# A graph layer and a mixture of experts: the test of the largest degree moved ahead of the last tile's last slot

### What is the reference?

```python
def _sage_layer(h, edge_src, edge_dst, deg_inv, W_self, W_neigh, b):
    msg = h[edge_src]
    agg = jax.ops.segment_sum(msg, edge_dst, num_segments=h.shape[0])
    mean = agg * deg_inv[:, None]
    return h @ W_self + mean @ W_neigh + b
deg = jax.ops.segment_sum(jnp.ones_like(edge_dst, dtype=x.dtype), edge_dst, num_segments=N)
deg_inv = 1.0 / jnp.maximum(deg, 1.0)
h = jax.nn.relu(_sage_layer(x, edge_src, edge_dst, deg_inv, W_self0, W_neigh0, b0))
out = _sage_layer(h, edge_src, edge_dst, deg_inv, W_self1, W_neigh1, b1)
...
x = x + _L0_gnn_ref(_layernorm(x, axis=-1), src, dst, ...)
x = x + _L0_ffn_ref(_layernorm(x, axis=-1)[None], ...)[0]
```

### What was edited?

The largest degree and the flag are worked out by VectorE just before the last slot's part of its program (before the third low part of the last tile), and TensorE loads the flag and takes the branch before the nine matmuls of the last slot instead of after them. The register that was loaded there is used by the first layer's aggregations, where the flag was loaded a second time before. The instructions are otherwise the same.

```diff
--- before.py
+++ after.py
@@ -878,6 +878,9 @@
         t_free = sem("t_free")
         y_st = sem("y_st")
         s_deg = sem("s_deg")
+        s_big = sem("s_big")
+        s_drow = sem("s_drow")
+        over = {}
         TURNS = {9: 0, 12: 1, 14: 2}
         HIGHS = {10: 0, 13: 1, 15: 2}
         LOWS = {11: 0, 13: 1, 15: 2}
@@ -910,6 +913,27 @@
                 for k in range(NT):
                     mm = e.matmul(ps[:, 3 + c, 0:w], ones_, adj_[:, k, a:a + w], start=(k == 0), stop=(k == NT - 1))
                 mm.then_inc(s_deg, 1)
+
+        def largest_degree(e):
+
+            for c, (a, w) in enumerate(COLS):
+                e.wait_ge(s_deg, c + 1)
+                e.tensor_reduce(deg_max[:, c:c + 1], ps[0:1, 3 + c, 0:w], AX.X, ALU.max).then_inc(s_big, 1)
+            e.wait_ge(s_big, 3)
+            e.tensor_reduce(deg_max[:, 3:4], deg_max[:, 0:3], AX.X, ALU.max).then_inc(s_big, 1)
+            e.wait_ge(s_big, 4)
+            e.tensor_scalar(deg_max[:, 4:5], deg_max[:, 3:4], EXACT, None, ALU.is_ge).then_inc(s_big, 1)
+            e.wait_ge(s_big, 5)
+            e.tensor_copy(flagi[:, 1:2], deg_max[:, 4:5]).then_inc(s_big, 1)
+
+        def inexact_sums(e):
+
+            e.wait_ge(s_big, 6)
+            over["big"] = e.value_load(flagi[0:1, 1:2], min_val=0, max_val=1)
+            with e.If(over["big"]):
+                sums(e, ones[0:P, :], adj_f)
+            with e.Else():
+                e.sem_inc(s_deg, 3)
 
         @on("tensor")
         def _(e):
@@ -923,6 +947,8 @@
 
             def body(m, last):
                 for t in range(SLOTS):
+                    if last and t == SLOTS - 1:
+                        inexact_sums(e)
                     own, k = divmod(t, KT)
                     if k == 0:
                         e.wait_ge(w_ok[own], 2 * m + 2)
@@ -1050,6 +1076,8 @@
                         rest_slab(e, 1, w_ok[1], 2 * m + 1)
                     if t == KT and not last:
                         rest_slab(e, 0, w_ok[0], 2 * m + 3)
+                    if last and t == SLOTS - 1:
+                        largest_degree(e)
                     if t in LOWS:
                         low(m, LOWS[t])
                     if last and t == 10:
@@ -1074,29 +1102,8 @@
 
 
 
-        s_big = sem("s_big")
-        s_drow = sem("s_drow")
-
-        @on("tensor")
-        def _(e):
-            e.wait_ge(s_big, 6)
-            big = e.value_load(flagi[0:1, 1:2], min_val=0, max_val=1)
-            with e.If(big):
-                sums(e, ones[0:P, :], adj_f)
-            with e.Else():
-                e.sem_inc(s_deg, 3)
-
         @on("vector")
         def _(e):
-            for c, (a, w) in enumerate(COLS):
-                e.wait_ge(s_deg, c + 1)
-                e.tensor_reduce(deg_max[:, c:c + 1], ps[0:1, 3 + c, 0:w], AX.X, ALU.max).then_inc(s_big, 1)
-            e.wait_ge(s_big, 3)
-            e.tensor_reduce(deg_max[:, 3:4], deg_max[:, 0:3], AX.X, ALU.max).then_inc(s_big, 1)
-            e.wait_ge(s_big, 4)
-            e.tensor_scalar(deg_max[:, 4:5], deg_max[:, 3:4], EXACT, None, ALU.is_ge).then_inc(s_big, 1)
-            e.wait_ge(s_big, 5)
-            e.tensor_copy(flagi[:, 1:2], deg_max[:, 4:5]).then_inc(s_big, 1)
             e.wait_ge(s_deg, 6)
             for c, (a, w) in enumerate(COLS):
                 e.tensor_scalar(yT[:, a:a + w], ps[:, 3 + c, 0:w], 1.0, None, ALU.max).then_inc(s_drow, 1)
@@ -1226,7 +1233,7 @@
 
         @on("tensor")
         def _(e):
-            big = e.value_load(flagi[0:1, 1:2], min_val=0, max_val=1)
+            big = over["big"]
             e.wait_ge(t_free, 3 * KT + 1)
             aggregate(e, FIRST, held[0][:2], big, lambda c: e.wait_ge(s_drow, 6) if c == 2 else None, z2_full)
             e.wait_ge(own_out, 3 * KT + 3)
```

### What does the profiler show before the change?

How to read it: one execution, slowest core, us unless ns; L and a number is a source line. 1 busy time by engine, 2 the same in 40 slices (tenths; PEclk the granted TensorE clock), 3 DMA queues, 4 the chain that set the end, 5 groups by cost and what they waited for, 6 DMA issues and landing times.

```text
span 1114.5 us, 17998 instructions
## 1 busy us (share of the span) xinstructions
PE 1056.4 (95%) x6444; PEld 1008.8 (91%) x6444; DVE 621.9 (56%) x1090; ACT 427.9 (38%) x934; POOL 190.7 (17%) x192
## 2 busy tenths in 40 slices
PE   4999999999989999999999999999999579999995
PEld 3999999999989999999999999999999469999994
DVE  6668888888743354324333442274222468878883
ACT  5555444443311222112121112164223257767772
POOL 5500000000000002000200020002443124454432
PEclk9999999999989999999999999999999759999998
DMA  6322133213126651004300430176655087999981
GB/s 192 92 94 72 51 109 107 66 44 107 70 71 187 200 162 40 1 2 134 98 1 15 144 98 1 38 238 185 182 169 207 6 306 244 314 308 288 306 223 29
DMA packets 72793, 144.95 MB, mean 130 GB/s; under 512 B 12822, under 2 KB 51667, under 8 KB 68209
## 3 DMA queue, kind: packets, MB, share of 16 engines
q1 hardware_dynamic: 61041, 112.50, 31.6%
q0 software_dynamic: 10976, 30.74, 10.8%
q10 hardware_dynamic: 672, 0.32, 0.1%
HBM read 108.40 MB, written 42.96 MB: 136 GB/s over the span
## 4 chain that ended last, share of the span: by engine, by line
PE 87%; DVE 4%; issue 3%; PEld 2%; DMA 1%; ACT 1%; DVEq 1%; POOLq 0%; SPq 0%; ACTq 0%; POOL 0%; PEldq 0%
PE ps L1460 20%; PE ps L937 14%; PE ps L1532 10%; PE ps L2098 9%; PE ps L1191 9%; PE ps L1499 8%; PE ps L2119 6%; PE ps L809 4%; PE ps L2084 2%; PEld ps L733 2%; PE ps L905 1%; DVE key_hot L802 1%; DVE adj L816 1%; PE ps L1518 1%; PE ps L911 1%
## 5 line engine op out<-in xcount | busy, mean ns | idle before, releaser
L1422 POOL TENSOR_TENSOR s_rows<-s_rows,b1t 125x1368 f32<-125x1368 f32 (+3 forms) x9 | 23.7, 2652 | 579.5 <-DMA s_rows<-in_x 579.5
L816 DVE TENSOR_TENSOR adj<-ps,adj 125x250 f32 x212 | 88.0, 415 | 41.8 <-PE ps L809 33.6
L937 PE MATMUL ps<-h_lo,w_hi 128*128 128x418 f32 x336 | 108.6, 372 | 0.0
L937 PE MATMUL ps<-h_hi,w_hi 128*128 128x418 f32 x336 | 100.4, 380 | 0.0
L1499 PE MATMUL ps<-z_hi,adj 125*125 125x342 f32 (+1 forms) x300 | 95.0, 322 | 1.2 <-DVE s_rows L1731 1.2
L1499 PE MATMUL ps<-z_lo,adj 125*125 125x342 f32 (+1 forms) x300 | 94.4, 320 | 0.6 <-issue 0.6
L937 PE MATMUL ps<-h_hi,w_lo 128*128 128x418 f32 x336 | 93.5, 360 | 0.0
L2189 DVE TENSOR_TENSOR w_lo<-w_raw,w_hi 128x2048 fp32r<-128x2048 f32 x34 | 77.8, 2289 | 25.5 <-ACT w_hi L2144 22.0
L1191 PE MATMUL ps<-adj,y_hi 125*128 125x416 f32 (+1 forms) x240 | 86.6, 361 | 3.8 <-issue 3.4
L1191 PE MATMUL ps<-adj,y_lo 125*128 125x416 f32 (+1 forms) x240 | 86.2, 359 | 1.4 <-issue 1.4
L809 PE MATMUL ps<-key_hot,src_hot 125*125 125x250 bf16 x424 | 80.9, 272 | 3.3 <-DVE adj L816 3.0
(11 more groups left out here) (299 smaller groups left out, 2664.9 us busy)
## 6 DMA issues: line engine op xcount, KB each, us to landing
w_raw<-in_L_ffn_ew SPq DMA_DIRECT2D x34, 1024.0 KB, 8.0
xin<-in_x SPq DMA_DIRECT2D x10, 448.0 KB
t_d<-xn SPq DMA_DIRECT2D x10, 448.0 KB
base<-x_d POOLq DMA_DIRECT2D x10, 448.0 KB, 4.2
out<-base POOLq DMA_DIRECT2D x10, 448.0 KB, 3.4
y_d<-y_hi SPq DMA_DIRECT2D x7, 625.0 KB
y_d<-y_lo SPq DMA_DIRECT2D x7, 625.0 KB
self_d<-self SPq DMA_DIRECT2D x7, 625.0 KB
```

The source lines that it names most:

```text
L816: e.tensor_tensor(cols, ps[0:P, 5 + b % 2, 0:KW].rearrange("p (t w) -> p t w", t=NT), cols, ALU.add).then_inc(self.took, 1)
L937: mm = e.matmul(BANK(m, own, c), wt[:, own, k, :], ht[:, k, a:a + w], start=(k == 0 and p == 0), stop=(k == KT - 1 and p == 2))
L1422: e.tensor_tensor(cols, cols, b1t[:, 0:w].rearrange("p (a n) -> p a n", a=1).to_broadcast([P, n, w]), ALU.add).then_inc(s_x, 1)
```

### What were the times without the change?

| | before |
|---|---|
| time, median of 3 runs | 1116.31 us (1115.01 to 1117.41) |
| profiled execution | 1116.28 us |
| its span in the trace | 1114.5 us |
| TensorE (PE) busy | 1056.4 us, 95% |
| VectorE (DVE) busy | 621.9 us, 56% |
| ScalarE (ACT) busy | 427.9 us, 38% |
| share of TensorE in the chain that ended last | 87% |
| mean granted clock of TensorE | 0.976 |

### What happened to the run time?

About level: a run takes 0.37% less time than it did.

| | before | after |
|---|---|---|
| time, median of 20 runs each | 1119.23 us (1115.01 to 1130.3) | 1113.87 us (1110.56 to 1120.91) |
| ratio | | 0.9963, 95% interval 0.9946 to 0.9981 |
| profiled execution | 1116.28 us | 1114.81 us |
| its span in the trace | 1114.5 us | 1113.1 us |
| TensorE busy | 1056.4 us | 1054.3 us |

The kernel is faster by 0.37% (0.19 to 0.54%), which is 4.1 us (2.1 to 6.0) of 1119.23; the medians lie 5.4 us apart, inside that interval. The 20 runs of before spread far wider than the three that stood ahead of the prediction.

The account below looks back on a forecast made before the run. TensorE was taken as the bound, idle 3.36 us for the flag, with about 2.3 us lost to half clock behind. Less possible pauses and the reciprocals' limit, 3.6 to 4.5 us go, most likely 4.4: 1111.9 us, between 1109.8 and 1114.2.

Parts of the forecast that it names:

- The sum at the third block: First aggregation's third block: starts between 332.9 and 333.8 us instead of 337.4, so 3.6 to 4.5 us go, most likely 4.4.
- the half clock: Behind TensorE's idle time before the first aggregation: clock 0.50 over the first 120 matmuls, about 2.3 us lost.
- the next limit: VectorE, first maximum to last reciprocal: needs 9.86 us, now from 323.02, so the third block may start at 332.9.
- The room for load and branch: Ahead of the last slot and at the aggregation's branch: pauses of at most about 1.1 us each.
- The step on the clock: TensorE after the last slot: clock expected to stay at 2.4 GHz, as a 1.40 us pause left matmuls at 0.195 us.
- The step that failed: Rest of the program behind the third block: nothing there depends on an absolute time; no size given for a loss.

### Why the change made it faster, and where the prediction missed

**The main cause is the time of the flag.** The kernel is 0.37% (4.1 us) faster because TensorE no longer stands idle until the flag is there. Before, VectorE reduced the degrees only behind the third low part, and TensorE, done with its last slot at 323.85 us, waited until 327.21. With the reductions moved ahead of that low part the flag is there at 319.7, while TensorE ends its last slot at 323.8. With that move alone, and load, branch and second load left where they were, the kernel took 1112.56 us against 1120.26 (ratio 0.9941, 0.9908 to 0.9974), and TensorE was through the first two aggregations just as early as in the full change: 29.80 us from the start of the two slots ahead of the last one (about 318.5 us) to the one-column matmuls that follow, against 34.49 in the kernel before.

**The sum at the third block was nearly right.** The third block of the first aggregation is the first that must wait for the reciprocals. The prediction had it start 3.6 to 4.5 us earlier, most likely 4.4; counted from the same start it came 4.80 us earlier (14.37 against 19.17), and 4.69 of that were left at the one-column matmuls. It is 3.36 us of idle time and 2.8 us of half clock (the first two blocks took 10.43 us and take 7.65), less 1.35 us of a new wait for the last reciprocal. The prediction had put the half clock at 2.3 us, as it took 0.195 us for a matmul at the full clock, where 180 of them in a row took 34.32 us, 0.191 each; and it had left room for pauses of load and branch that did not come. That the wait for the reciprocals becomes the next limit, at 332.9 us, was foreseen and measured at 332.92.

**The room for load and branch, up to 1.1 us at each of two places, was not used.** The 2.17 us between flag and first matmul were seen by a TensorE with nothing left to do. With the flag early, loads and branches run while matmuls that were issued before still occupy the array: there was no idle time with one load and one branch ahead of the last slot, none with two loads, and none with all of it behind the last slot. The Trainium skill, page "TensorE: Matmul & The Clock Gate", section "Architectural detail: the array is 16× 32×32, not 1× 128×128", gives TensorE's queue a depth of 64 instructions; the traces agree in so far as the array worked without a gap across these loads and branches. One run bounds this: with 18 matmuls added to the kernel before, in place of its idle time, the flag came late but TensorE was busy, and a pause of 2.15 us stood behind the added matmuls all the same. It ends 1.43 us after a block of instructions landed at 328.02 us; in the kernel before no block was on its way between the flag and the first matmul at 327.21 (the next starts at 328.20). It is not told whether the late flag or the changed code held that block up.

**The step on the clock held at its place and failed behind it.** The clock stayed at 1.00 through the first two aggregations. Adding 18 matmuls to the kernel before, in the idle time, kept it at 1.00 as well, with a pause of 2.15 us left, so the half clock did come from the 3.36 us of idle time. But in the profiled execution the changed kernel lost it at 351 to 355 us (0.63), behind the 20 one-column matmuls that follow the first two aggregations and, some 18 us earlier, the new wait; the 120 matmuls there took 24.55 us in place of 22.9 (at 0.19 each), 1.7 us of the 4.69. With the flag's move alone it fell there too (0.61). In another execution of the changed kernel, and with only the second load put back, it stayed at 1.00 there with the same wait. With the third block waiting for the maximum only, and so not for the reciprocals, it stayed as well, in one trace; as it can stay with the wait too, what brings it down there is open.

**The step that failed is that nothing behind takes any of the gain back.** The prediction held that nothing behind depends on an absolute time, and so had no term for what follows. In both traces of the changed kernel TensorE was 4.7 us ahead at the one-column matmuls, and 3.4 and 6.8 us ahead at the router's first products, but the span ended only 1.5 and 1.4 us earlier. The experts' stage takes the rest back, where GpSimd's transfers keep their own pace. In the profiled execution TensorE stood still for 2.64 us among the experts' transposes: the rows that they read landed only 1.5 us earlier than before (906.06 us against 907.56), though the last gather was issued 4.05 us earlier. In the other execution that pause was absent and TensorE's last matmul came 6.4 us earlier than before (from the same start); the program's end was then set by GpSimd's scatters, which waited 38.2 us for their own transfers, against 15.9 in the kernel before. Three of the five traces with the early flag end in this chain, which the prediction left out; one of them, with only the second load put back, ended 3.9 us later than the kernel before. How much the kernel loses there over many executions is not told: the 20 runs leave 4.1 us (2.1 to 6.0) in all. That this agrees with the 4.4 us forecast is in part luck, since the half clock was put 0.5 us too low and the loss behind at nothing.

**The absolute time was set too low, and the range too narrow.** The forecast of 1111.9 us started from 1116.31, the median of three runs that lay within 2.4 us. Over 20 runs the same kernel has 1119.23, 2.9 us more, and spreads over 15 us. The saving forecast, 4.4 us or 0.39%, agrees with the ratio of 0.9963, which is 0.37% (0.19 to 0.54%). The changed kernel's median of 1113.87 lies 2 us above the forecast, just inside the range, which ended at 1114.2; but 0.9963 of 1119.23 is 1115.1, above it. Pauses of 0.5 to 5 us that differ between executions of one program, or between programs that differ in a few instructions, had no term in the range.

**What the pauses are, and what stays open.** In the two layers they stand where TensorE waits for nothing that the profile names, and they end with the landing of instructions. Four of them in two traces of the kernel before (1.40 and 0.58 us; 0.53 and 1.53) and three with 18 matmuls added to it (2.15, 1.67 and 4.90) end 1.26 to 1.50 us after a 16 KB block has landed on the DMA queue of instructions, q8. That is not chance: moments that lie 1.0 to 1.65 us behind such a landing make up 5% of the time from 338 to 740 us in every trace. And at the start of the second layer's second aggregation stage all eight traces have a pause of 0.49 to 1.01 us (the profile puts five of them down to VectorE), which ends 1.52 to 1.54 us after the landing, whether the block took 0.96 us or 1.47. The Trainium skill, page "Runtime: NRT & Kernel Launch", section "Instruction fetch mechanics", says that a branch taken to code outside the fetched pages must wait for a fetch. The traces agree in so far as the pauses end with a fetch; no run changes the fetching alone, so that the branches make these pauses is not shown. The kernel before with 18 matmuls added met 10.8 us of pauses in four places, the last of them (2.11 us) a wait for gathered rows, which landed 0.09 us before its end. It took 1127.78 us in place of 1120.26, with all of its ten runs above 1124, so the pauses depend on the program too, and a part of the measured 0.37% may be theirs.

### What carries over to other kernels?

A branch that depends on data is cheap for TensorE when its flag is ready early: compute the flag in the spare time of another engine, well ahead; here the place of load and branch then made no difference. An idle stretch that brings the half clock can be worth nearly twice its length (here 3.36 us and 2.8 us behind it), so price both. Before forecasting the end of the program, look for the second chain that runs beside the bounding engine (here the gathers and scatters of the experts), since it takes back what lies beyond its slack, and take the level from more than three runs. A pause that the profile puts down to nothing should be held against the DMA queues: here a block of instructions or a gathered row had landed just before its end.

### What did the runs show of the hardware?

Two loads of a flag into TensorE's register, with two branches, cost no time between two matmuls 0.19 us apart, while the same sequence on an idle TensorE took 2.17 us from flag to first matmul. Pauses of TensorE of 0.4 us and more that the profile puts down to nothing ended 1.1 to 1.6 us after a 16 KB block of instructions had landed (in the two layers), or 0.09 us after gathered rows had (the experts' transposes); the same pause differed between executions of one program (0.58 and 1.53 us, 2.64 us and none). So did the clock behind 20 one-column matmuls (0.63 in one execution, 1.00 in another). A gather of rows took 3.7, 4.1 and 6.6 us from its issue to its landing in three traces. A scatter of result rows took 2.70 us at the very end of the program, alone, and up to 12.84 us earlier in the same execution, while gathers and loads of weights ran beside it.
